# A two-layer conditioned transformer: the low part of each feed-forward chunk made in two halves

## The chip, the cores and the metric

The kernel runs on one core of a Trainium2 chip. The metric is the device time of one launch in microseconds, the median of the runs shown. The core has a matrix engine (PE, whose weight loads the profile lists apart as PEld), a vector engine (DVE), an activation engine (ACT), a general engine (POOL), and a queue engine (SP) that issues the DMAs. Each engine has its own instruction list, worked off in order; engines wait for each other through semaphores.

## The reference

128 sequences of 64 tokens with 256 features go through two layers. Layer 0 scales and shifts its layer norms by a condition and gates its two residuals; layer 1 has rotary attention, a mask and an additive residual. Cut to the feed-forward part, on which the change lies:

```python
# layer 0
z = _layernorm(x, ln2_g, ln2_b)
z = z * (1.0 + gamma2[:, None, :]) + beta2[:, None, :]
z = jax.nn.gelu(z @ fc1_w + fc1_b, approximate=False) @ fc2_w + fc2_b   # 256 -> 1024 -> 256
x = x + z * alpha2[:, None, :]
# layer 1
h = _ada_norm(x, cond, ln2_g, ln2_b, ada2_w, ada2_b)
ff = jax.nn.gelu(h @ ff_w1 + ff_b1, approximate=False) @ ff_w2 + ff_b2   # 256 -> 1024 -> 256
return residual + ff
```

Ahead of it in each layer stand a norm, attention with 16 heads of 16 features within each sequence of 64 tokens, and the projection with its residual.

## The kernel before

The 8192 tokens are worked in 16 tiles of 512 tokens (4 groups of 128), first all tiles of layer 0, then all of layer 1. One step of the loop works on several tiles at once: attention of tile u, the feed-forward part of tile u-1, and the norm, queries, keys and values of tile u+1; the last two chunks of the feed-forward part of tile u-2 end in the same step. What each engine does in a step is a list written out by hand (`step` of each engine), so an instruction stands behind whatever its engine's list has ahead of it. Steps 2 to 13 of each layer are a hardware loop; the others are written out.

A float32 product is made from three passes of a reduced-precision product: each operand is split into a high part (a cast) and a low part (what the cast lost), and `product` (line 886) runs high by high, low by high and high by low.

The feed-forward part goes in 8 chunks of 128 hidden features, m = 0 to 7, each for 512 tokens:

- PE `hidden(m)`: six matmuls of 512 columns into bank C.
- ACT `hidden(m)` (line 740): Gelu from C into `hact[:, m % 2, :]`. ACT `hidden_high(m)` (line 745): the high part `h_hi`.
- POOL `hidden_low(m)` (line 551): the low part, `h_lo = hact - h_hi`, one subtraction of 128x512, which adds 1 to the semaphore `h_lo`.
- PE `back(m)`: waits for `h_lo` and then makes, for each of the 4 token groups, three matmuls of 256 columns into the banks D0 and D1. Twelve matmuls in all; groups 0 and 1 read the first 256 tokens of `h_hi` and `h_lo`, groups 2 and 3 the last 256.

The buffers alternate (m % 2), so ACT's Gelu of chunk m waits until the low part of chunk m-2 is done, and `hidden_high` and `hidden_low` of chunk m wait until `back(m-2)` is.

What else stands on POOL's list between these chunks: `second_rstd` (lines 541 to 545: three small operations that give ACT's `second_norm` its factors, line 689), `first_rstd` (lines 530 to 536: four small operations for ACT's `first_norm`, line 683), `x1_bias` and `residual_bias` (lines 562 to 575, 128x1024), and in layer 1 `rotated` (line 591) and `rotated_low` (line 597), four of each a step. In layer 1 a part of the list reads: rotated(3), hidden_low(4), rotated_low(2), rotated_low(3), first_rstd, hidden_low(5).

PE's list around the six chunks that a step begins: project(1), back(0), hidden(2), back(1), queries_keys(0), hidden(3), ... , weigh_values(3, 1) (line 1036), back(4), turn_heads(3) (line 1047), values(1), hidden(6), project(3), back(5), hidden(7). ACT's list ends a step with: values(1) (line 735, which moves what PE's values(1) made), first_norm (line 683, needs first_rstd), two small copies, hidden(6), hidden_high(6). PE's hidden(7) needs ACT's hidden(6), since both use bank C. back(6) and back(7) come in the next step.

Of the kernel before, what the change touches and what calls it, by code (L numbers as in the profile page):

```python
# [30 lines left out]
F32 = mybir.dt.float32  # L31
F32R = mybir.dt.float32r
U8 = mybir.dt.uint8
ALU = mybir.AluOpType
# [3 lines left out]
P = 128  # L38
# [4 lines left out]
MC = FF // P  # L43
# [21 lines left out]
def build(nc, t, out):  # L65

    ctx = ExitStack()
    with ctx:
        def sb(name, shape, dt=F32):
            return ctx.enter_context(nc.sbuf_tensor(name, shape, dt))  # L70
# [4 lines left out]
        def sem(name):  # L75
            return ctx.enter_context(nc.semaphore(name))
# [46 lines left out]
        hact = sb("hact", [P, 2, TILE])  # L123
        hb = [sb("h_hi", [P, 2, TILE], F32R), sb("h_lo", [P, 2, TILE], F32R)]
# [82 lines left out]
        pe_f1, gelu, h_hi, h_lo, pe_f2 = sem("pe_f1"), sem("gelu"), sem("h_hi"), sem("h_lo"), sem("pe_f2")  # L207
# [5 lines left out]
        def upto(u, n, k):  # L213
            return u * n + k

        def known(u):
            return isinstance(u, int)

        def await_(eng, semaphore, count):

            if not (known(count) and count <= 0):
                eng.wait_ge(semaphore, count)
# [282 lines left out]
        def _(pool):  # L505
# [42 lines left out]
            def hidden_low(tile, m):  # L548
                await_(pool, pe_f2, upto(tile, MC, m - 1))
                pool.wait_ge(h_hi, upto(tile, MC, m + 1))  # L550
                pool.tensor_tensor(hb[1][:, m % 2, :], hact[:, m % 2, :], hb[0][:, m % 2, :].bitcast(F32),  # L551
                                   ALU.subtract).then_inc(h_lo, 1)

            def bias_of(bias):
                return bias[:, :].rearrange("p (o d) -> p o d", o=1).to_broadcast([P, G, D])
# [44 lines left out]
            def step(u, n, a, b, c, p):  # L600
                if c is not None:
                    second_rstd(u - 1, G - 1)
                if p is not None:
                    hidden_low(u - 2, MC - 2)
                if c is not None:
                    x1_bias(u - 1, c)
                if p is not None:
                    hidden_low(u - 2, MC - 1)
# [4 lines left out]
                if c is not None:  # L613
                    hidden_low(u - 1, 0)
# [36 lines left out]
        def _(act):  # L651
# [84 lines left out]

            def hidden(tile, layer, m):
                act.wait_ge(pe_f1, upto(tile, MC, m + 1))
                await_(act, h_lo, upto(tile, MC, m - 1))
                nc.scalar.activation(hact[:, m % 2, :], C[:, :], ACT.Gelu, bias=b1_col[:, layer, m:m + 1]).then_inc(gelu, 1)  # L740

            def hidden_high(tile, m):
# [20 lines left out]
            def step(u, n, a, b, c, p):  # L763
                if p is not None:
                    hidden(u - 2, p, MC - 1)
                    hidden_high(u - 2, MC - 1)
# [28 lines left out]
                if c is not None:  # L795
                    hidden(u - 1, c, 0)
# [7 lines left out]
                if c is not None:  # L804
                    hidden(u - 1, c, 1)
                    hidden_high(u - 1, 1)
# [74 lines left out]
        def _(pe):  # L881
            def product(dst, pairs, first_start=True, last_stop=True, **kw):

                todo = [(l[p], r[q]) for l, r in pairs for p, q in PASSES]
                for n, (l, r) in enumerate(todo):
                    ins = nc.tensor.matmul(dst, l, r, start=first_start and n == 0,  # L886
                                           stop=last_stop and n == len(todo) - 1, **kw)
                return ins

            def w(base, width, k, lo, n):  # L890
                return [w_slice(p, base, width, k, lo, n) for p in range(2)]
# [176 lines left out]
            def back(tile, m):  # L1068
                if m == 0:
                    if known(tile) and tile == NT:  # L1070
                        pe.wait_ge(w_lo[3], 2)
                    await_(pe, f2_read, upto(tile, 2, 0))
                pe.wait_ge(h_lo, upto(tile, MC, m + 1))
                for g in range(G):
                    ins = product(Dk[g // 2][:, (g % 2) * D:(g % 2 + 1) * D],
                                  [([hb[p][:, m % 2, g * P:(g + 1) * P] for p in range(2)], w(W_FF2, D, m, 0, D))],
                                  first_start=(m == 0 and g % 2 == 0), last_stop=(m == MC - 1), skip_group_check=True)
                ins.then_inc(pe_f2, 1)

            def step(u, n, a, b, c, p):  # L1080
# [6 lines left out]
                if p is not None:  # L1087
                    back(u - 2, MC - 2)
# [9 lines left out]
                if p is not None:  # L1098
                    back(u - 2, MC - 1)
# [21 lines left out]
                if c is not None:  # L1121
                    back(u - 1, 0)
                    hidden(u - 1, 2)
                    back(u - 1, 1)
# [458 lines left out]
```

## Time and profile before

| | |
|---|---|
| median of 3 runs | 1976.14 us (1975.19 to 1976.7) |
| the profiled execution | 1976.43 us |
| its span, first to last instruction | 1974.6 us |
| mean granted TensorE clock | 0.984 |
| PE / PEld busy | 1813.7 us (92%) / 1642.7 us (83%) |
| ACT / DVE busy | 1314.2 us (67%) / 1238.8 us (63%) |
| POOL busy | 850.4 us (43%), of it 330.3 us in `hidden_low` |
| DMA queues' share of 16 engines' span | 37.6% |

The busy shares are averages over a start-up of some 130 us, sixteen steps of about 58 us in each layer, and a tail of some 100 us in which only the feed-forward part of the last tile is left. PE is the busiest engine by far, but a busy matmul row overlaps the next one (its end is modelled), so what PE loses at a wait is read from the starts of its matmuls and not from the idle column alone.

### The profile page before, as it was taken

The page shows a single profiled execution, that of the slowest core. Times are in us where ns is not written, and L with a number is a line of the kernel's source. Part 1 is how long each engine was busy: PE and PEld are TensorE (multiplying, and loading weights), DVE is VectorE, ACT ScalarE, POOL GpSimd, SP SyncE. Part 2 cuts the span into 40 slices and gives each one's busy share as a digit, 9 for nine tenths or more (in the row PEclk, how much of TensorE's full clock was granted, in tenths as well). Part 3 has the DMA queues.
Part 4 walks back from the last instruction along what each step waited for, and adds up shares of the span by engine and source line. Part 5 has one row for each costly group of instructions (what it writes and reads, how often), then busy time and mean ns, then how long its engine had stood idle before and what let it go on. Part 6 is the DMA issues. An engine that isn't in the chain of part 4 may idle for free.

```text
span 1974.6 us, 41731 instructions
## 1 busy us (share of the span) xinstructions
PE 1813.7 (92%) x12623; PEld 1642.7 (83%) x12623; DVE 1238.8 (63%) x2973; ACT 1314.2 (67%) x2315; POOL 850.4 (43%) x1036
## 2 busy tenths in 40 slices
PE   4679999999999999999898999999999999999997
PEld 4668888888888888888787889888988888888885
DVE  5657556766655666765666567666566766665651
ACT  3446776676677677677666666676776676677663
POOL 2123333333333334333444555555555455556533
PEclk7889999999999999999999999999999999999999
DMA  6454333444433444433343233333323333322320
GB/s 166 111 124 127 80 98 101 124 115 122 109 90 98 107 117 117 127 93 92 110 141 101 59 103 96 94 102 107 85 78 108 92 94 101 105 82 84 94 63 32
DMA packets 330275, 199.84 MB, mean 101 GB/s; under 512 B 160994, under 2 KB 314596, under 8 KB 330212
## 3 DMA queue, kind: packets, MB, share of 16 engines
q1 hardware_dynamic: 330212, 199.06, 37.6%
q8 instruction: 32, 0.52, 0.1%
q14 instruction: 31, 0.25, 0.0%
HBM read 80.98 MB, written 17.33 MB: 50 GB/s over the span
## 4 chain that ended last, share of the span: by engine, by line
PE 58%; issue 15%; ACT 6%; DVE 6%; SPq 6%; POOL 5%; DMA 4%; POOLq 0%; ACTq 0%; DVEq 0%
PE D L886 15%; PE A L886 11%; PE C L886 10%; PE B L886 8%; PE B L1036 7%; PE B L1022 4%; POOL h_lo L551 3%; DMA x_res<-in_x 3%; ACT x_in L683 2%; SPq L321 2%; SPq L418 2%; ACT v_blocks L735 2%; PE A L1008 1%; ACT hact L740 1%; PE E L1047 1%
## 5 line engine op out<-in xcount | busy, mean ns | idle before, releaser
L551 POOL TENSOR_TENSOR h_lo<-hact,h_hi 128x512 fp32r<-128x512 f32 x256 | 330.3, 1290 | 340.4 <-ACT h_hi L745 332.4
L886 PE MATMUL D<-wgt_hi,h_hi 128*128 128x256 f32 x1024 | 302.8, 296 | 33.0 <-POOL h_lo L551 26.6
L886 PE MATMUL D<-wgt_lo,h_hi 128*128 128x256 f32 x1024 | 290.6, 284 | 0.0
L886 PE MATMUL D<-wgt_hi,h_lo 128*128 128x256 f32 x1024 | 290.5, 284 | 0.0
L740 ACT ACTIVATE hact<-C,b_col 128x512 f32<-128x512 f32 x256 | 176.3, 689 | 146.0 <-PE C L886 143.8
L886 PE MATMUL A<-k_pad,q_pad 128*128 128x256 f32 x1536 | 259.9, 296 | 13.9 <-DVE exps L1341 6.8
L1036 PE MATMUL B<-v_blocks,probs_turned 128*128 128x68 f32 x2048 | 254.1, 271 | 0.0
L1036 PEld LDWEIGHTS B<-v_blocks,probs_turned 128*128 128x128 f32 x2048 | 248.5, 192 | 5.6 <-ACT probs_turned L754 2.6
L754 ACT COPY probs_turned<-B 128x512 f32<-128x512 f32 x256 | 147.8, 585 | 154.7 <-PE B L1022 154.5
L1335 DVE TENSOR_REDUCE mx<-A 128x8 f32<-128x512 f32 x256 | 174.1, 680 | 116.1 <-PE A L1008 61.0
L886 PE MATMUL C<-z_hi,wgt_hi 128*128 128x512 f32 x512 | 213.6, 417 | 29.9 <-ACT hact L740 27.8
L886 PEld LDWEIGHTS D<-wgt_hi,h_hi 128*128 128x128 f32 x1024 | 196.3, 192 | 47.7 <-POOL h_lo L551 25.7
L886 PEld LDWEIGHTS A<-k_pad,q_pad 128*128 128x128 f32 x1536 | 214.4, 194 | 18.6 <-issue 7.3
L749 ACT ACTIVATE exps<-exps 128x512 f32<-128x512 f32 x256 | 161.1, 630 | 79.2 <-DVE exps L1341 78.5
L886 PE MATMUL C<-z_hi,wgt_lo 128*128 128x512 f32 x512 | 201.2, 393 | 0.0
L886 PE MATMUL C<-z_lo,wgt_hi 128*128 128x512 f32 x512 | 200.9, 392 | 0.0
L886 PEld LDWEIGHTS D<-wgt_hi,h_lo 128*128 128x128 f32 x1024 | 196.8, 192 | 1.3
L886 PEld LDWEIGHTS D<-wgt_lo,h_hi 128*128 128x128 f32 x1024 | 196.5, 192 | 0.0
L1341 DVE TENSOR_TENSOR exps<-A,mx 128x512 f32<-128x512 f32 x256 | 174.3, 681 | 4.8 <-PE B L1022 0.5
L541 POOL TENSOR_SCALAR rs<-mv 128x1 f32<-128x1 f32 x128 | 30.0, 234 | 322.7 <-DVE mv L1392 320.1
L1022 PE MATMUL B<-ident,exps 128*128 128x128 f32 x1024 | 157.8, 277 | 8.3 <-DVE o_sb L1359 4.9
L1359 DVE TENSOR_TENSOR o_sb<-B,rden 64x128 f32<-64x128 f32 x512 | 146.5, 286 | 26.7 <-PE E L1047 9.5
(138 smaller groups left out, 4224.7 us busy)
## 6 DMA issues: line engine op xcount, KB each, us to landing
k_pad<-k_flat SPq DMA_DIRECT2D x512, 64.0 KB, 2.0
q_pad<-q_flat SPq DMA_DIRECT2D x256, 128.0 KB, 2.3
gates<-gates SPq DMA_DIRECT2D x64, 256.0 KB, 4.4
x_bias<-x_bias SPq DMA_DIRECT2D x32, 512.0 KB, 3.4
rotation<-rotation SPq DMA_DIRECT2D x256, 64.0 KB, 1.9
x_in<-in_x SPq DMA_DIRECT2D x16, 512.0 KB, 3.9
gates<-gated_bias SPq DMA_DIRECT2D x32, 256.0 KB, 4.8
x_res<-in_x SPq DMA_DIRECT2D x16, 512.0 KB, 4.3
```

Of the source, the lines that this page charges most:

```text
L321: sp.dma_start(dst, src, **kw).then_inc(done, 16)
L418: sp.dma_start(kpad[n][r, :, :, j, :].rearrange("p c q n -> p (c q) n").bitcast(F32), flat[1][r, g, :, :, :].rearrange("p c q n -> p (c q) ...
L551: pool.tensor_tensor(hb[1][:, m % 2, :], hact[:, m % 2, :], hb[0][:, m % 2, :].bitcast(F32), ALU.subtract).then_inc(h_lo, 1)
L740: nc.scalar.activation(hact[:, m % 2, :], C[:, :], ACT.Gelu, bias=b1_col[:, layer, m:m + 1]).then_inc(gelu, 1)
L749: nc.scalar.activation(exps[:, b, :], exps[:, b, :], ACT.Exp, scale=SCORE_SCALE).then_inc(s_exp, 1)
L754: nc.scalar.copy(pt[:, b, :], B[b][:, :]).then_inc(pt_moved, 1)
L886: ins = nc.tensor.matmul(dst, l, r, start=first_start and n == 0, stop=last_stop and n == len(todo) - 1, **kw)
L1022: ins = nc.tensor.transpose(B[b][:, n * P:(n + 1) * P], exps[:, b, n * P:(n + 1) * P], ident[:, :])
L1036: ins = nc.tensor.matmul(B[b][:, n * 68:(n + 1) * 68], pt[:, b, n * P:(n + 1) * P], moving, start=True, stop=True)
L1335: nc.vector.tensor_reduce(mx[:, b, :], A[b][:, :].rearrange("p (h k) -> p h k", k=S), AX.X, ALU.max)\
L1341: nc.vector.tensor_tensor(exps[:, b, :].rearrange("p (h k) -> p h k", k=S), A[b][:, :].rearrange("p (h k) -> p h k", k=S), mx[:, b, :].rea ...
L1359: ins = nc.vector.tensor_tensor(o_sb[p, b, :].rearrange("p (n j d) -> p n j d", n=4, j=2), sums_of(b)[p, :, x, :, 0:HD], rden[p, b, :].rea ...
```

## The change

POOL's `hidden_low` makes the low part in two subtractions of 128x256, tokens 0 to 255 and then 256 to 511; each adds 1 to `h_lo`, so a chunk now adds 2. PE's `back` waits for the first half before group 0 and for the second half before group 2. ACT's `hidden` counts in halves where it waits for the low part of chunk m-2; what it waits for is the same.

```diff
             def hidden_low(tile, m):
                 await_(pool, pe_f2, upto(tile, MC, m - 1))
                 pool.wait_ge(h_hi, upto(tile, MC, m + 1))
-                pool.tensor_tensor(hb[1][:, m % 2, :], hact[:, m % 2, :], hb[0][:, m % 2, :].bitcast(F32),
-                                   ALU.subtract).then_inc(h_lo, 1)
+                for half in range(2):
+                    part = slice(half * 2 * P, (half + 1) * 2 * P)
+                    pool.tensor_tensor(hb[1][:, m % 2, part], hact[:, m % 2, part], hb[0][:, m % 2, part].bitcast(F32),
+                                       ALU.subtract).then_inc(h_lo, 1)
...
             def hidden(tile, layer, m):
                 act.wait_ge(pe_f1, upto(tile, MC, m + 1))
-                await_(act, h_lo, upto(tile, MC, m - 1))
+                await_(act, h_lo, upto(tile, 2 * MC, 2 * m - 2))
...
-                pe.wait_ge(h_lo, upto(tile, MC, m + 1))
                 for g in range(G):
+                    if g % 2 == 0:
+                        pe.wait_ge(h_lo, upto(tile, 2 * MC, 2 * m + 1 + g // 2))
                     ins = product(Dk[g // 2][:, (g % 2) * D:(g % 2 + 1) * D],
                                   [([hb[p][:, m % 2, g * P:(g + 1) * P] for p in range(2)], w(W_FF2, D, m, 0, D))],
```

## Rows read from the trace of the kernel before

**Rows 1.** The page: busy time of the engines; the costliest group (mean ns, idle before, releaser).
```profile
PE 1813.7 (92%) x12623; PEld 1642.7 (83%) x12623; DVE 1238.8 (63%) x2973; ACT 1314.2 (67%) x2315; POOL 850.4 (43%) x1036
L551 POOL TENSOR_TENSOR h_lo<-hact,h_hi 128x512 fp32r<-128x512 f32 x256 | 330.3, 1290 | 340.4 <-ACT h_hi L745 332.4
```

**Rows 2.** Waits of PE, whole span: idle us in total, times, longest us.
```profile
PE C L886 <- ACT hact L740: 27.8, 32, 1.5
PE D L886 <- POOL h_lo L551: 26.6, 66, 1.7
PE A L886 <- DMA q_pad<-q_flat: 2.1, 1, 2.1
```

**Rows 3.** Timeline, PE, layer 0, back(0), queries_keys(0): start us, us, line, operation, [idle before].
```profile
544.24 0.28 PE L886 MATMUL E<-wgt_lo,ot_hi 128*128 128x256 f32 x1
544.80 0.36 PE L886 MATMUL D<-wgt_hi,h_hi 128*128 128x256 f32 x1 [0.28 <-POOL h_lo L551]
544.99 0.28 PE L886 MATMUL D<-wgt_hi,h_lo 128*128 128x256 f32 x1
...
549.12 0.40 PE L886 MATMUL A<-y_hi,wgt_hi 128*128 128x512 f32 x1
```

**Rows 4.** Timeline, PE and PEld, layer 0: back(4) and back(5), whose waits were met before.
```profile
570.26 1.00 PE L1036 MATMUL B<-v_blocks,probs_turned 128*128 128x68 f32 x8
571.07 0.37 PE L886 MATMUL D<-wgt_hi,h_hi 128*128 128x256 f32 x1
...
576.22 0.28 PE L886 MATMUL E<-wgt_lo,ot_hi 128*128 128x256 f32 x1
...
576.46 0.28 PE L886 MATMUL D<-wgt_hi,h_lo 128*128 128x256 f32 x1
...
576.22 0.19 PEld L886 LDWEIGHTS D<-wgt_hi,h_hi 128*128 128x128 f32 x1
```

**Rows 5.** Timeline, POOL, layer 0: hidden_low(0), which back(0) of rows 3 waits for.
```profile
543.37 1.29 POOL L551 TENSOR_TENSOR h_lo<-hact,h_hi 128x512 fp32r<-128x512 f32 x1 [7.25 <-ACT h_hi L745]
```

**Rows 6.** Groups of POOL by form, its widest and narrowest two-input operation: busy us, mean ns.
```profile
L562 POOL TENSOR_TENSOR x_bias<-x_bias,x_res 128x1024 f32<-128x1024 f32 x16 | 38.4, 2397 | 0.0
L534 POOL TENSOR_TENSOR nb<-mv,rs 128x4 f32<-128x4 f32 x32 | 6.4, 200 | 2.5
```

**Rows 7.** Timeline, PE, layer 1: weigh_values, back(4), back(5), hidden(7).
```profile
1464.31 1.00 PE L1036 MATMUL B<-v_blocks,probs_turned 128*128 128x68 f32 x8
1465.56 0.38 PE L886 MATMUL D<-wgt_hi,h_hi 128*128 128x256 f32 x1 [0.25 <-POOL h_lo L551]
...
1471.45 0.39 PE L886 MATMUL D<-wgt_hi,h_hi 128*128 128x256 f32 x1 [0.45 <-POOL h_lo L551]
...
1473.68 0.50 PE L886 MATMUL C<-z_hi,wgt_hi 128*128 128x512 f32 x1 [0.53 <-ACT hact L740]
```

**Rows 8.** Timeline, POOL, layer 1: rotated(3), hidden_low(4), end of first_rstd, hidden_low(5).
```profile
1462.98 1.30 POOL L591 TENSOR_TENSOR rotation<-rotation 128x512 f32<-128x512 f32 x1
1464.24 1.27 POOL L551 TENSOR_TENSOR h_lo<-hact,h_hi 128x512 fp32r<-128x512 f32 x1
...
1469.92 0.24 POOL L536 TENSOR_SCALAR nb<-nb 128x4 f32<-128x4 f32 x1 [0.20 <-POOL nb L534]
1470.12 1.28 POOL L551 TENSOR_TENSOR h_lo<-hact,h_hi 128x512 fp32r<-128x512 f32 x1
```

**Rows 9.** Timeline, ACT, layer 1: first_norm, then (after two small copies) hidden(6).
```profile
1470.61 2.08 ACT L683 ACTIVATE x_in<-x_in,nb,rs 128x256 f32<-128x256 f32 x4
...
1472.94 0.69 ACT L740 ACTIVATE hact<-C,b_col 128x512 f32<-128x512 f32 x1
```

**Rows 10.** Timeline, DVE, layer 0: the low part that queries_keys(0) of rows 3 needs.
```profile
547.28 0.69 DVE L1282 TENSOR_TENSOR y_lo<-B,y_hi 128x512 fp32r<-128x512 f32 x1 [0.43 <-ACT y_hi L705]
```

**Rows 11.** Timeline, PE and POOL, last tile: back(3) and its hidden_low(3).
```profile
1953.49 0.39 PE L886 MATMUL D<-wgt_hi,h_hi 128*128 128x256 f32 x1 [1.09 <-POOL h_lo L551]
...
1952.18 1.26 POOL L551 TENSOR_TENSOR h_lo<-hact,h_hi 128x512 fp32r<-128x512 f32 x1 [1.52 <-ACT h_hi L745]
```

## The prediction

> **What bounds the kernel now.** I read the page first, for the busy shares. PE is busy 92% of the span, ACT 67%, POOL 43% [rows 1]. POOL's subtraction takes 1290 ns, 256 times, and POOL mostly sits idle ahead of it: 332.4 of its 340.4 us of idle time there end with ACT's high part [rows 1]. So POOL is not a bound by its load. What counts is how long PE waits behind it.
>
> Next the waits of PE. Its second largest entry is the one that the change aims at: D products behind `h_lo`, 26.6 us in 66 waits [rows 2]. The largest is hidden(7) behind ACT's Gelu, 27.8 us in 32 waits [rows 2].
>
> Then the timelines of one step in each layer, to see where the 66 waits lie. 14 are back(0) in layer 0, one a step, of 0.2 to 0.35 us each [rows 3]. Two lie where the layers change. 42 are in layer 1: 13 at back(0), shaped like that of layer 0, 15 at back(4) and 14 at back(5) [rows 7]. 8 are in the tail, of 0.3 to 1.2 us [rows 11]. A step is one serial loop: PE from back(0) to values(1), then ACT's values, first_norm and hidden(6), then PE's hidden(7), then DVE and PE up to back(0) again. What is won ahead of values(1) is won for the step; what is won between values(1) and hidden(7) only lengthens the wait of hidden(7).
>
> **What one wait costs.** In layer 0 the last matmul ahead of back(0) starts at 544.24 and the second of back(0) at 544.99, 0.75 us later [rows 3]. Where the same wait was met long before, the same two starts are 0.24 us apart, 0.12 us a matmul [rows 4]. The wait costs 0.51 us, not the 0.28 us of the idle column.
>
> **The price of half a subtraction.** No row shows a two-input POOL operation of 256 elements. It lies between 0.20 us for 4 elements [rows 6] and 1.29 us for 512 [rows 1]. From 512 to 1024 elements the time grows from 1290 to 2397 ns [rows 1, 6], 2.16 ns an element; back from 512 that gives 1290 - 256 x 2.16 = 737 ns. I take 0.74 us, by the nearest row, 512. Two are 1.47 us, so a chunk costs POOL 0.18 us more (256 x 0.18 = 46 us, in POOL's idle time, save for the stretch in layer 1 below).
>
> **Layer 0, back(0).** hidden_low(0) starts at 543.37 [rows 5] and PE starts 0.14 us after its end, 544.66 [rows 3, 5]. The first half is seen at 543.37 + 0.74 + 0.14 = 544.25. PE is free for back(0) at 544.24 + 0.12 = 544.36, so that wait is gone. The second half is seen at 543.37 + 1.47 + 0.14 = 544.98; group 2 is due six matmuls later, at 544.36 + 0.72 = 545.08, its weight load 0.12 us earlier [rows 4], at 544.96. That is tight: I take off 0.03 us and credit 0.48 us a step, 14 x 0.48 = 6.7 us. What is next late: queries_keys(0), at 549.12, needs the low part of y that DVE ends at 547.28 + 0.69 = 547.97 [rows 3, 10]. POOL's 0.18 us can move that, since second_rstd(0) stands behind hidden_low(0) on POOL and ACT's second_norm(0) waits for it ahead of the cast that DVE needs: 548.15 against 549.12 - 0.48 = 548.64. Covered; if not, the step would lose at most the 0.18 us.
>
> **Layer 1.** Each of 13 steps has the same 0.48 us at back(0). At back(4) weigh_values starts at 1464.31 and D at 1465.56, 1.25 us later [rows 7]; with the wait met that is 0.81 us [rows 4], so 0.44 us are there to win. The first half of hidden_low(4), from 1464.24 [rows 8], is seen at 1464.24 + 0.74 + 0.14 = 1465.12, when PE is free too (1464.31 + 0.81). But another path ends there. POOL goes from rotated(3) at 1462.98 to hidden_low(5) at 1470.12 without waiting for others [rows 8], so the 0.18 us delays first_rstd, which ends at 1469.92 + 0.24 = 1470.16. ACT's first_norm starts at 1470.61 [rows 9]; it could start at 1470.16 + 0.18 + about 0.09 of signal = 1470.43. Of the 0.44 us, 0.18 us are left. rotated(3) itself follows PE through DVE, so the 0.48 us holds for POOL too. A step wins 0.66 us; two steps have no wait at back(0). 13 x 0.66 + 2 x 0.18 = 8.9 us. The 14 waits at back(5) are worth nothing: hidden(7) at 1473.68 waits for ACT's Gelu, 1472.94 + 0.69 [rows 7, 9].
>
> **The rest.** At the change of layers 2 x 0.5 = 1.0 us. In the tail POOL's half is on the path: back(3) starts 0.05 us after hidden_low(3), at 1953.49; with the half 1952.18 + 0.74 + 0.05 = 1952.97 [rows 11], 0.52 us. Six of eight count so (the other two, back(6) and back(7) of the tile before the last, lie beside a chain of DVE and ACT), less where PE is free only later: 2.8 us.
>
> **Costed at nothing.** ACT's new count waits for the same event; the low part of chunk m-2 is 0.18 us later and long past. The second wait on PE: a wait already met costs nothing at back(5) (0.12 us a matmul throughout, rows 4); it cannot cost less than nothing, and at most one load of 0.19 us [rows 4]. Queued behind it are groups 2 and 3, then all of PE's list, and who waits for those is hidden_high and hidden_low of chunk m+2. On SP nothing is added; the transfers that wait for POOL's rotated_low come 0.18 us later, and PE waited for such a transfer once in the whole span [rows 2].
>
> **The sum.** 6.7 + 8.9 + 1.0 + 2.8 = 19.4 us off the profiled execution's 1976.43 us (span 1974.6): 1957.0. The median of the runs is 0.3 us lower, 1976.14, so the same sum gives 1956.7.
>
> **The rivals.** *Half the gain in layer 1.* rotated(3) waits for a transfer that SP issues in turn; if that does not follow PE, the 0.48 us at back(0) ends at POOL, and layer 1 keeps 15 x 0.18 = 2.7 us: 13.2 us in all, 1963. For it: POOL has no slack there [rows 8]. Against: the transfer starts from DVE, which follows PE's queries_keys.
>
> *The half costs nearly the whole, slower.* If POOL's price is mostly fixed, the second half comes late at group 2 and first_rstd late for ACT. At 0.9 us for a half, layer 0's second half is seen at 543.37 + 1.80 + 0.14 = 545.31, 0.23 us after group 2 is due, plus 0.07 us for the restart (0.19 against 0.12, rows 3): 0.51 becomes some 0.15 us, while first_norm in layer 1 is 0.33 us late. The two cancel: that is the point. At 1.29 us each, layer 0 loses 0.57 us a step and layer 1 some 1.7 us: about 30 us more, 2007. Against it: 1290 to 2397 ns for twice the width [rows 1, 6].
>
> *The second wait breaks PE's run, slower.* In the rows the weight load of a D product starts at 576.22, with the matmul ahead of it, 0.12 us before its own [rows 4]. If a wait inside the chunk held each load of group 2 until its turn, 256 x 0.12 = 31 us would stand against 19.4: 1988; from 0.076 us a chunk on it is slower. The Trainium skill, page "TensorE: Matmul & The Clock Gate", section "Architectural detail: the array is 16× 32×32, not 1× 128×128", says that PE's queue pulls weight loads ahead of matmuls under way, in a partial window; by it, this rival holds wherever the wait is not yet met when the load could go. Against: a wait stands ahead of back(5) as well, and that load was not held.
>
> *The change does nothing* (within 4 us): only with a half of about 0.8 to 0.9 us.
>
> **Chances.** The forecast, 1950 to 1963: 0.64. Half the gain, 1963 to 1971: 0.18. More than forecast, if the 0.44 us of back(4) is kept whole and more: 0.06. Nothing: 0.05. The two slower rivals: 0.03 and 0.04. The range goes from 1947 (POOL's 0.18 us costs nothing: 7.1 + 13 x 0.95 + 2 x 0.44 + 3.8 = 24 us, and some 5 us for other waits that shrink) to 1971. Differences under 0.2% (4 us) can't be told from none. Faster by more: 0.84; within: 0.08; slower: 0.08.
>
> **What would show it.** 512 subtractions of about 740 ns; PE's waits behind `h_lo` down from 26.6 us to under 10, left at back(5) and in the tail; hidden(7) still waiting for ACT; starts of back(0) 0.5 us closer a step in layer 0 and 0.66 us in layer 1. Wrong would be: halves of over 0.85 us, waits ahead of group 2 in most chunks, or first_norm waiting for first_rstd by more than now.

## The result and the profile after

| kernel | median, us | runs from - to | ratio to before, 95% interval | profiled run's span |
|---|---|---|---|---|
| before | 1975.75 | 1973.17 - 1976.70 | | 1974.6 |
| changed | 1968.59 | 1966.02 - 1970.07 | 0.9966 [0.9954, 0.9978] | 1965.1 |

The change wins 7 us; 19.4 us were forecast. First the page of the changed kernel (engines; the group of the halves), beside [rows 1]:

```profile
PE 1809.9 (92%) x12623; PEld 1641.7 (84%) x12623; DVE 1238.4 (63%) x2973; ACT 1310.5 (67%) x2315; POOL 887.3 (45%) x1292
L553 POOL TENSOR_TENSOR h_lo<-hact,h_hi 128x256 fp32r<-128x256 f32 x512 | 367.1, 738 | 332.2 <-ACT h_hi L747 324.8
```

A half takes 738 ns; the forecast worked with 737. So the price is not what went wrong. PE's waits, beside [rows 2] (idle us in total, times, longest):

```profile
PE C L888 <- ACT hact L742: 35.8, 56, 1.5
PE D L888 <- POOL h_lo L553: 15.0, 22, 0.9
```

PE waits for `h_lo` 22 times instead of 66, and 15.0 instead of 26.6 us. But its wait for ACT's Gelu went from 32 times and 27.8 us to 56 times and 35.8 us: 24 new waits. They are in the timeline of PE of the changed kernel, in a layer 0 step as that of [rows 3]:

```profile
541.06 0.28 PE L888 MATMUL E<-wgt_lo,ot_hi 128*128 128x256 f32 x1
541.17 0.28 PE L888 MATMUL D<-wgt_hi,h_hi 128*128 128x256 f32 x1
541.29 0.28 PE L888 MATMUL D<-wgt_hi,h_lo 128*128 128x256 f32 x1
...
565.60 0.50 PE L888 MATMUL C<-z_hi,wgt_hi 128*128 128x512 f32 x1 [0.26 <-ACT hact L742]
...
576.00 0.50 PE L888 MATMUL C<-z_hi,wgt_hi 128*128 128x512 f32 x1 [1.23 <-ACT hact L742]
```

back(0) did what was forecast. From the last matmul ahead of it to its second one there are 0.23 us, where there were 0.75 [rows 3]: 0.52 us won. Yet 24 us later hidden(5), at 565.60, waits for Gelu. It had no wait in the kernel before. hidden(7), at 576.00, waits 1.23 us as it did before.

The same place in ACT's timeline, first of the kernel before, then of the changed one. Each pair is the table load for Gelu and the Gelu of chunk 4, which hidden(5) waits for:

```profile
564.85 1.28 ACT L740 ACT_TABLE_LOAD   x1
...
567.20 0.69 ACT L740 ACTIVATE hact<-C,b_col 128x512 f32<-128x512 f32 x1 [1.07 <-PE C L886]
```

```profile
563.56 1.28 ACT L742 ACT_TABLE_LOAD   x1 [2.41 <-PE C L888]
564.86 0.69 ACT L742 ACTIVATE hact<-C,b_col 128x512 f32<-128x512 f32 x1
```

Before, the load of 1.28 us ran while PE still made its product; ACT was then idle 1.07 us until the product was there. After, ACT is idle first, 2.41 us until the product is there, and only then loads the table. The load now lies between PE's product and Gelu. Counted from the start of turn_heads(1) in the same step (541.68 before, 538.50 after), Gelu(4) starts at 25.52 us before and at 26.36 us after: 0.84 us later, although PE's product came about 0.5 us earlier.

ACT's instruction list has the reason. The lines for chunk 3 in the loop, before and after (chunk 4 has the same, and the trace has chunk 4's in this order: in the changed kernel the register operation that waits for `pe_f1` starts at 563.50, the load at 563.56):

```
before   L738 REGISTER_ALU
         L740 ACT_TABLE_LOAD [waits h_lo]
         L740 ACTIVATE hact<-C,b_col 128x512 [waits pe_f1]

after    L740 REGISTER_ALU
         L222 REGISTER_ALU [waits pe_f1]
         L742 ACT_TABLE_LOAD
         L742 ACTIVATE hact<-C,b_col 128x512 [waits h_lo]
```

The source puts two waits ahead of Gelu: first `pe_f1` (PE's product), then `h_lo`. The table load is not in the source; it is put in where the function changes from Exp to Gelu. Before, no instruction stood between the two waits, and the load took the wait for `h_lo`, Gelu the one for `pe_f1`. The new count, 2 * MC a tile instead of MC, has to be worked out from the loop's variable. That register operation comes after the wait for `pe_f1` in the source, so it carries that wait, and all that follows, the table load too, stands behind it. In the tiles that are written out the counts are constants; there the list is that of before in both kernels.

The waits of ACT, first before and then changed, count the loads that stand behind PE's product:

```profile
ACT L740 <- PE C L886: 41.2, 24, 1.7
```

```profile
ACT L742 <- PE C L888: 110.4, 48, 3.3
```

24 were there already (chunk 0, where the list of before has a register operation between the waits too); the change adds 24, the number of PE's new waits and of the steps in the two loops.

This splits the span in a way that can be seen. PE's turn_heads(1) waits once a step; its start is a mark for the step. Marks 2, 14, 18 and 30 bound the two hardware loops of twelve steps; in the changed kernel's timeline of PE these are:

```profile
189.66 0.44 PE L1049 MATMUL E<-ident,o_sb 128*128 128x128 f32 x2 [0.80 <-DVE x_res L1387]
...
887.38 0.44 PE L1049 MATMUL E<-ident,o_sb 128*128 128x128 f32 x2 [0.78 <-DVE x_res L1387]
...
1137.31 0.44 PE L1049 MATMUL E<-ident,o_sb 128*128 128x128 f32 x2 [0.31 <-DVE x_res L1387]
...
1833.91 0.44 PE L1049 MATMUL E<-ident,o_sb 128*128 128x128 f32 x2 [0.31 <-DVE x_res L1387]
```

In the kernel before they stand at 193.04, 890.34, 1145.72 and 1841.45.

| stretch | before, us | changed, us | won | forecast |
|---|---|---|---|---|
| up to mark 2 | 193.04 | 189.66 | 3.4 | 0.5 |
| layer 0, loop (12 steps) | 697.30 | 697.72 | -0.4 | 5.8 |
| change of layers, written out | 255.38 | 249.93 | 5.4 | 1.8 |
| layer 1, loop (12 steps) | 695.73 | 696.60 | -0.9 | 7.9 |
| from mark 30 to the end | 133.15 | 131.19 | 2.0 | 3.5 |

Both loops, which were to bring 13.7 us, bring nothing (1.2 us of the layer 1 loop's loss are one late step, told below); what was won lies in the written-out steps, and not all of it is the change's. In the written-out step from mark 1 to mark 2 it is 58.09 - 57.61 = 0.48 us, the forecast to the hundredth. The other 2.9 us of the first row are start-up (mark 1 lay between 132 and 138 us in the profiled runs, whatever the kernel) and not the change's. The change of layers varies too: e4_two_waits, a run below without halves, takes 253.2 us there, 2.1 less than before, so how much of the 5.4 us is the change's stays open. That makes 9.5 us of span in this pair of executions; the medians say 7.

In layer 1 the changed kernel's timeline shows the same new wait, at hidden(5), then back(5) and hidden(7), to be read beside [rows 7]:

```profile
1455.51 0.50 PE L888 MATMUL C<-z_hi,wgt_hi 128*128 128x512 f32 x1 [0.27 <-ACT hact L742]
...
1463.96 0.38 PE L888 MATMUL D<-wgt_hi,h_hi 128*128 128x256 f32 x1 [0.68 <-POOL h_lo L553]
...
1466.32 0.50 PE L888 MATMUL C<-z_hi,wgt_hi 128*128 128x512 f32 x1 [0.67 <-ACT hact L742]
```

### The profile page after: what moved, and what is told of

Read it like the earlier page. It is cut to its first block, busy times and chain, and to the rows that moved or that the text cites. A ratio compares the mean times of both kernels' runs of the same rounds, so it can differ in the third digit from the quotient of the medians.

```text
span 1965.1 us, 42299 instructions
## 1 busy us (share of the span) xinstructions
PE 1809.9 (92%) x12623; PEld 1641.7 (84%) x12623; DVE 1238.4 (63%) x2973; ACT 1310.5 (67%) x2315; POOL 887.3 (45%) x1292
## 4 chain that ended last, share of the span: by engine, by line
PE 58%; DVE 14%; issue 12%; POOL 6%; ACT 5%; SPq 3%; DMA 1%; DVEq 0%; ACTq 0%; POOLq 0%
PE D L888 13%; PE C L888 12%; PE A L888 11%; PE B L1038 6%; PE B L888 6%; PE B L1024 4%; DVE o_sb L1362 2%; PE E L888 2%; ACT x_in L685 2%; SPq L321 2%; DVE exps L1344 2%; POOL q_flat L599 2%; DVE mx L1338 2%; ACT hact L742 2%; PE A L1010 1%
## 5 line engine op out<-in xcount | busy, mean ns | idle before, releaser
L553 POOL TENSOR_TENSOR h_lo<-hact,h_hi 128x256 fp32r<-128x256 f32 x512 | 367.1, 738 | 332.2 <-ACT h_hi L747 324.8
L888 PE MATMUL C<-z_hi,wgt_hi 128*128 128x512 f32 x512 | 216.9, 424 | 37.8 <-ACT hact L742 35.8
L742 ACT ACT_TABLE_LOAD x93 | 119.3, 1283 | 111.2 <-PE C L888 110.4
```

The costliest lines, as they stand in the source:

```text
L553: pool.tensor_tensor(hb[1][:, m % 2, part], hact[:, m % 2, part], hb[0][:, m % 2, part].bitcast(F32), ALU.subtract).then_inc(h_lo, 1)
```

## The experiments

The theory after this: the halves win what was forecast, and in the loops the place of the table load gives it back. The rivals: the count of two or its register operation costs by itself; the second wait costs PE; the gain was never there. The step times below are taken between marks 2 and 14 (layer 0) and 19 and 30 (layer 1), over 12 and 11 steps; before they are 58.11 and 57.97 us, in the changed kernel 58.14 and 57.94. The kernel before had a median of 1978.17 us beside the first four runs and of 1977.4 us beside the last four.

**e1_swap: the two waits of ACT exchanged, everywhere.**

```
             def hidden(tile, layer, m):
-                act.wait_ge(pe_f1, upto(tile, MC, m + 1))
                 await_(act, h_lo, upto(tile, 2 * MC, 2 * m - 2))
+                act.wait_ge(pe_f1, upto(tile, MC, m + 1))
```

> The changed kernel with the two waits of ACT's Gelu in the other order: first the low part of chunk m-2, then PE's product. Theory 1 (the doubled count puts a register operation between the two waits, and the table load of the Gelu now stands behind the wait for PE; its 1.28 us then end in a wait of hidden(5)): the table load goes ahead of the wait again, hidden(5) no longer waits for hact, and the time falls to 1954 to 1961 us, as the sum of the prediction had it. Rival (POOL's 0.18 us a chunk, or the second wait on PE, took the gain): no change against the changed kernel, 1967 to 1970 us.

Measured: 1961.96 us, ratio 0.9923 [0.9909, 0.9936], steps of 57.61 and 57.31 us. A step wins 0.50 us in layer 0 and 0.67 us in layer 1; forecast were 0.48 and 0.66. The time is just above the 1954 to 1961 us expected: in the written-out steps the exchange does harm. There the counts are constants and the table load takes the later of the two waits in the source, which is now `pe_f1`. In the last tile but one, ACT's timeline of this kernel shows the load behind PE's product:

```profile
1907.62 1.28 ACT L742 ACT_TABLE_LOAD   x1 [2.41 <-PE C L888]
1908.92 0.69 ACT L742 ACTIVATE hact<-C,b_col 128x512 f32<-128x512 f32 x1
```

**e2_count: no halves, only the new count** (the kernel before, whose one subtraction adds 2).

```
-                                   ALU.subtract).then_inc(h_lo, 1)
+                                   ALU.subtract).then_inc(h_lo, 2)
...
-                await_(act, h_lo, upto(tile, MC, m - 1))
+                await_(act, h_lo, upto(tile, 2 * MC, 2 * m - 2))
...
-                pe.wait_ge(h_lo, upto(tile, MC, m + 1))
+                pe.wait_ge(h_lo, upto(tile, 2 * MC, 2 * m + 2))
```

> The kernel before, one subtraction of 512 tokens, which adds 2 to h_lo; PE and ACT count in twos. Nothing else is changed. Theory 1: ACT's Gelu of chunk 4 comes up to 1.28 us later; hidden(5) had some 1.0 us to spare, so PE waits 0.3 us and restarts, 0.4 to 0.5 us a step in 28 steps: 1986 to 1991 us. Rival: a count is only a number, 1974 to 1977 us.

Measured: 1996.36 us, ratio 1.0104 [1.0086, 1.0122], steps of 58.78 and 58.69 us. The count alone, with the work unchanged, costs 0.67 and 0.71 us a step, and 17.7 us in the 24 loop steps of the profiled pair (1.9 us of it in the first step of layer 1's loop, told below); 18.2 us lie between the medians. That is more than the 1986 to 1991 us expected, which put a step at 0.4 to 0.5 us. PE's timeline shows the new wait at hidden(5), and ACT's the load behind the product. PE's idle column shows 0.26 us there, but from the start of the matmul ahead to that of hidden(5)'s second are 0.87 us, and 0.36 in the kernel before: 0.51 us of the 0.67. Where the other 0.16 us go stays open.

```profile
573.95 0.50 PE L886 MATMUL C<-z_hi,wgt_hi 128*128 128x512 f32 x1 [0.26 <-ACT hact L740]
```

```profile
571.91 1.28 ACT L740 ACT_TABLE_LOAD   x1 [2.42 <-PE C L886]
573.21 0.69 ACT L740 ACTIVATE hact<-C,b_col 128x512 f32<-128x512 f32 x1
```

**e3_one_wait: e1_swap, but PE waits once for both halves.**

```
+                pe.wait_ge(h_lo, upto(tile, 2 * MC, 2 * m + 2))
                 for g in range(G):
-                    if g % 2 == 0:
-                        pe.wait_ge(h_lo, upto(tile, 2 * MC, 2 * m + 1 + g // 2))
```

> Two subtractions of 256 tokens, the waits of ACT's Gelu swapped as in e1_swap, but PE waits for both halves before group 0. What is left is POOL's price alone, 0.18 us later at each of 27 waits of back(0) and in first_norm of layer 1. Theory 1 with the prediction's sum: 27 x 0.18 and 15 x 0 to 0.18 us above the kernel before: 1980 to 1984 us. Rival (POOL's price is what took the gain): more, 1985 us or above.

Measured: 1990.4 us, ratio 1.0069 [1.0048, 1.0089], steps of 58.20 and 58.21 us. By its steps, each longer than before, the gain comes from PE's start on the first half. The whole time, though, lies above the 1980 to 1984 us expected, where the rival stood (1985 us or above). It holds e1_swap's table loads in the written-out steps as well, so it can't decide; e8_one_wait repeats it without them.

**e4_two_waits: no halves, but two waits on PE for the same count**, ahead of groups 0 and 2.

```
-                pe.wait_ge(h_lo, upto(tile, MC, m + 1))
                 for g in range(G):
+                    if g % 2 == 0:
+                        pe.wait_ge(h_lo, upto(tile, MC, m + 1))
```

> The kernel before, one subtraction, but PE waits for it twice, ahead of group 0 and ahead of group 2 (the second wait is always met). The cost of a met wait inside a chunk by itself. Theory 1: nothing, 1974 to 1978 us. Rival (the second wait breaks PE's run of weight loads): 256 x 0.04 to 0.12 us more, 1986 to 2007 us.

Measured: 1978.06 us, ratio 1.0002 [0.9993, 1.0012], steps of 58.11 and 57.98 us. A second wait that is already met costs nothing in 256 chunks.

**e5_swap_loop: the changed kernel, with ACT's waits exchanged in the loops alone.**

```
+                if known(tile):
                     act.wait_ge(pe_f1, upto(tile, MC, m + 1))
                     await_(act, h_lo, upto(tile, 2 * MC, 2 * m - 2))
+                else:
+                    await_(act, h_lo, upto(tile, 2 * MC, 2 * m - 2))
+                    act.wait_ge(pe_f1, upto(tile, MC, m + 1))
```

> The changed kernel with ACT's two waits ahead of the Gelu exchanged only in the hardware loop, so that the table load stands behind h_lo in the loop and in the written-out tiles alike. Theory (the table load's place took the gain): steps of 57.6 us in layer 0 and 57.3 us in layer 1, as in e1_swap, and without e1_swap's exposed table loads in the written-out tiles (some 0.5, 1.7 and 1.3 us there), so 2 to 4 us less than e1_swap: ratio to before 0.990 to 0.992, PE's wait for C behind ACT's Gelu back at 27 to 29 us. Rival (e1_swap gained by something else that comes with the exchange in every tile): no better than e1_swap, ratio 0.992 to 0.994.

Measured: 1956.38 us (1952.49 to 1963.45), ratio 0.9907 [0.9888, 0.9926]. That is 21 us between the medians and 18 us by the ratio; 19.4 were forecast. The list in the loop is now `REGISTER_ALU [waits h_lo]`, `ACT_TABLE_LOAD`, `ACTIVATE [waits pe_f1]`. ACT's timeline, chunk 4 in layer 0, and PE's waits:

```profile
560.59 1.28 ACT L746 ACT_TABLE_LOAD   x1
...
562.93 0.69 ACT L746 ACTIVATE hact<-C,b_col 128x512 f32<-128x512 f32 x1 [1.06 <-PE C L892]
```

```profile
PE C L892 <- ACT hact L746: 29.2, 32, 1.2
...
PE D L892 <- POOL h_lo L553: 14.8, 22, 1.4
```

The load runs ahead of PE's product again, the 24 new waits are gone (32 as before), and the 44 waits behind `h_lo` stay gone. By stretches it wins 0.7, 6.0, 4.3, 6.3 and 4.5 us, 21.9 us of span. Steps are 57.61 and 57.29 us.

**e6_count_swap: e2_count with the same exchange.** No halves.

> The kernel before with its one subtraction adding 2 to the count (as e2_count) and, in the hardware loop only, ACT's two waits exchanged. Theory (only the table load's place cost time in e2_count): the whole 20 us of e2_count are gone, steps of 58.1 us in layer 0 and 58.0 in layer 1, ratio to before 0.999 to 1.001. Rival (the register operation or the count of two costs by itself): it stays near e2_count, 1.005 to 1.010, with steps of 58.4 us or more.

Measured: 1979.21 us, ratio 1.0015 [1.0006, 1.0024], steps of 58.11 and 57.97 us, those of the kernel before. So the count and its register operation cost nothing in a step; the place of the load is all of e2_count's loss there. The exchange also takes the load of chunk 0 out from behind PE's product (ACT's 24 waits of that kind in the kernel before are gone), and by these steps that wins nothing: the gain of e5_swap_loop is the halves'. The time is just above the 0.999 to 1.001 expected. The rest of 0.15% lies outside of these steps: 1.4 us of it is one late transfer, told below; what the other 1.5 us are was not settled.

**e7_rstd_short: e5_swap_loop, with two of first_rstd's four small POOL operations ahead of rotated_low(2).**

```
+                if n is not None:
+                    first_shift(u + 2)      # add EPS, negate the mean
                 if a == 1:
                     rotated_low(u + 1, 2)
                     rotated_low(u + 1, 3)
                 if n is not None:
                     first_rstd(u + 2)       # pow, product
```

> e5_swap_loop, and on POOL the first and last of first_rstd's four small operations (add EPS, negate the mean) go ahead of rotated_low(2), so that its chain behind rotated_low(3) is 0.7 us shorter. Theory (in layer 1 ACT's first_norm waits some 0.31 us for POOL's first_rstd, which keeps a step from having the whole of what back(0) and back(4) win): steps of layer 1 go from 57.3 to 57.0 us, 13 times 0.3 = 4 us less than e5_swap_loop, layer 0 the same as there. Rival (rotated_low, 0.5 us later, delays the transfer of the queries and PE's scores, or another wait is right behind): layer 1 stays at 57.2 to 57.5 us, the time within 2 us of e5_swap_loop.

Measured: 1955.95 us, ratio 0.9895 [0.9880, 0.9909]; steps of 57.61 and 57.07 us, near the 57.0 us expected. In e5_swap_loop ACT's first_norm waits for POOL in layer 1, in e7_rstd_short it doesn't; ACT's timelines of the one and the other:

```profile
1457.32 2.08 ACT L685 ACTIVATE x_in<-x_in,nb,rs 128x256 f32<-128x256 f32 x4 [0.31 <-POOL nb L536]
```

```profile
1459.11 2.08 ACT L689 ACTIVATE x_in<-x_in,nb,rs 128x256 f32<-128x256 f32 x4
```

A layer 1 step is 0.23 us shorter, 0.91 us under that of before; the forecast's two terms without POOL's limit were 0.48 + 0.44 = 0.92. The 4 us expected do not show in the whole time, which can't be told from e5_swap_loop's, as the intervals overlap; the profiled run lost 2.0 us to the clock in its last tile (11.83 us against 9.79 between the two places of the last section).

**e8_one_wait: e5_swap_loop, but PE waits once for both halves** (the edit of e3_one_wait).

> e5_swap_loop, but PE waits once for both halves ahead of group 0. It leaves nothing of the change but the 0.12 to 0.18 us that two halves cost POOL more than one whole. Theory (the gain is PE's start on the first half): steps of 58.2 us in layer 0 and in layer 1, ratio to before 1.002 to 1.004. Rival (a part of the gain comes from the exchanged waits): below 1.000.

Measured: 1984.51 us, ratio 1.0042 [1.0029, 1.0055], steps of 58.18 and 58.20 us, as expected (the ratio just above its range); PE waits 36.1 us behind `h_lo`. Two halves without the wait between them only cost: 0.07 us a step in layer 0 and 0.23 in layer 1. The gain is the earlier start.

## Why the prediction was wrong

The step that failed is in "Costed at nothing": "ACT's new count waits for the same event; the low part of chunk m-2 is 0.18 us later and long past." The event was indeed long past: in the changed kernel Gelu(4), which carries that wait, starts 0.02 us after its load ends. But the count changed the instructions around the wait, and a 1.28 us table load, hidden until then, moved onto the path between PE's product and Gelu. Its price stands in e2_count: 0.67 and 0.71 us a step, as much as the halves win, or more. The trace of before had the cover in it: the load at 564.85 without a wait, and 1.07 us of idle time behind it. The forecast never looked at what stood between ACT's two waits. It named no such rival. Its range, 1947 to 1971, holds 1968.59, but that is luck: that end stood there for another cause, half the gain in layer 1. Two of its signs went the other way as well. PE's waits behind `h_lo` fell to 15.0 us and not under 10, in part as each wait of back(5) in layer 1 grew from some 0.47 to 0.68 us. And first_norm came to wait for first_rstd (0.37 to 0.39 us in most layer 1 steps), which was to mean that the forecast is wrong, though its own sum for layer 1 had POOL as the limit there.

The other steps, each by its own number:

- *Price of a half, 0.74 us*: 738 ns. Two of them overlap a little: POOL is busy 367.1 us with them and was 330.3, 0.14 us more a chunk where 0.18 were counted.
- *Layer 0, 0.48 us a step*: 0.48 in the written-out step; 0.50 in the loop with the load ahead (e5_swap_loop). In the changed kernel's loop, nothing.
- *Layer 1, 0.66 us a step, held there by POOL's first_rstd*: 0.67 in e1_swap, 0.68 in e5_swap_loop. That POOL was the limit is shown by e7_rstd_short, which shortens it and gets 0.91. ACT's first_norm waits 0.31 us for POOL in e5_swap_loop. The 0.09 us of signal in the sum stood in no row; in e5_swap_loop first_norm starts 0.03 us after POOL's operation ends.
- *back(5) is worth nothing, hidden(7) waits for ACT anyway*: so it came out. In the changed kernel hidden(7) waits 0.67 us for Gelu (0.53 before) and back(5) 0.68.
- *Tail 2.8 us*: from mark 30 on, e5_swap_loop wins 4.5 us, 1.0 of it in the step after the mark, where 0.7 were counted. The term was some 0.7 us too small. The changed kernel won 2.0 there; 2.3 us of the difference are its clock, which fell in the last tile.
- *A met wait on PE costs nothing*: so in e4_two_waits. The changed kernel's weight loads show it too: the last but one line is the load for group 2, whose matmul is at 541.89; it starts with the matmul ahead.

```profile
541.54 0.19 PEld L888 LDWEIGHTS D<-wgt_hi,h_lo 128*128 128x128 f32 x1
541.66 0.19 PEld L888 LDWEIGHTS D<-wgt_lo,h_hi 128*128 128x128 f32 x1
541.78 0.19 PEld L888 LDWEIGHTS D<-wgt_hi,h_hi 128*128 128x128 f32 x1
541.90 0.19 PEld L888 LDWEIGHTS D<-wgt_hi,h_lo 128*128 128x128 f32 x1
```

- *Half the gain, as rotated(3) waits for a transfer that does not follow PE*: not so in general, as layer 1's 0.68 us shows. It happened in one step, the first of the layer 1 loop: there POOL's rotated(3) waited 1.85 us for its transfer in e5_swap_loop, where it had waited 0.16 us before. That step took 59.16 us instead of 58.02, and 59.46 in e6_count_swap, which has no halves. It is late in all eight kernels with the count of two a chunk (59.0 to 61.6 us, 59.20 in the changed one) and in neither with the count of one (58.02, and 58.04 in e4_two_waits), so it goes with the count and not with the halves. The DMA records have a likely cause. In e5_swap_loop 63 of the transfer's 64 parts have landed by 1161.39; the last lands at 1163.07, and a 16 KB transfer of instructions starts at 1160.77 and takes 1.21 us. In the kernel before, that transfer starts at 1173.12, after the last landing at 1172.95. No run tried whether the one holds up the other.

The table load itself: the Trainium skill, "ScalarE: Activation LUTs", section "What ACT_TABLE_LOAD costs", gives 1283 ns for the load and adds 1380 ns of drain for a switch. This trace agrees on the first, 1.28 us. It shows no drain beside it, and here the measurement decides: in the changed kernel Gelu starts at 564.86, 1.30 us after its load's start at 563.56.

## What to carry to other kernels

Before an edit of a semaphore's count is costed at nothing, look at what stands between the waits of that instruction on its engine: an automatic table load, or a register operation for a count that depends on the loop, goes to one side or the other of a wait, and can come out of hiding. Compare the instruction lists of both kernels, not only the work. Of two waits ahead of such a load, the one that ends early should be the one that the load stands behind; where loop and written-out steps place it differently, write both orders.

## What the runs showed of the hardware that was not expected

*TensorE's clock in the last tile.* In five of the ten profiled runs, those of the changed kernel, e2_count, e3_one_wait, e4_two_waits and e7_rstd_short, the granted clock fell to 0.50 of full speed, 1.2 of 2.4 GHz, in the last tile, for some 7 us (in e4_two_waits about half of that). In those of before, e1_swap, e5_swap_loop, e6_count_swap and e8_one_wait it stayed at 1.00 at this place. Windows of the changed kernel and of e5_swap_loop at the same place (stretch, length, busy us of PE, PEld, DVE, ACT, POOL with counts, granted clock, DMA share, GB/s):

```profile
1926.00:1930.00 4.00, 1.79 (x13) 1.49 (x12) 3.04 (x5) 0.59 (x1) 1.27 (x2) 1.00 0.00 0
...
1932.00:1937.00 5.00, 4.22 (x14) 3.55 (x14) 0.00 (x0) 2.44 (x4) 1.42 (x2) 0.50 0.31 121
```

```profile
1916.00:1920.00 4.00, 1.92 (x15) 1.49 (x12) 2.91 (x5) 0.59 (x1) 1.40 (x3) 1.00 0.00 0
...
1922.50:1926.00 3.50, 3.14 (x19) 2.59 (x20) 0.00 (x0) 2.23 (x4) 1.43 (x2) 1.00 0.39 154
```

Ahead of it PE had been busy for 1.79 of 4 us in the one and 1.92 in the other, nearly the same. What it cost, from rows of PE at the same two places of the list (a C product, then a D product): 1944.99 - 1932.87 = 12.12 us in the changed kernel against 1932.65 - 1922.86 = 9.79 us in e5_swap_loop, so 2.3 us:

```profile
1932.87 0.80 PE L888 MATMUL C<-z_hi,wgt_hi 128*128 128x512 f32 x1 [0.78 <-ACT hact L742]
...
1944.99 0.39 PE L888 MATMUL D<-wgt_hi,h_hi 128*128 128x256 f32 x1 [0.87 <-POOL h_lo L553]
```

```profile
1922.86 0.50 PE L892 MATMUL C<-z_hi,wgt_hi 128*128 128x512 f32 x1 [0.78 <-ACT hact L746]
...
1932.65 0.39 PE L892 MATMUL D<-wgt_hi,h_hi 128*128 128x256 f32 x1 [0.87 <-POOL h_lo L553]
```

So the changed kernel's profiled run lost two things that e5_swap_loop's did not: 13.7 us in the loops to the table load (6.44 in layer 0 and 7.21 in layer 1, between the same marks), and some 2.3 us in its tail to the clock. How often the clock falls there in the runs that are only timed, the trace can't tell.
